# A two-layer local-attention block: the feed-forward's first norm, turns and weight casts placed among the attention's last blocks

### What does this kernel compute?

```python
def _layer(x, wqkv, qs, ksc, wo, lg, lb, w1, b1, w2, b2):
    h = shift_token(x)
    q, k, v = split(h @ wqkv)                 # 8 heads of 64
    q, k = rotary_xpos(l2norm(q) * qs, l2norm(k) * ksc)
    o = local_attention(q, k, v)              # windows of 128, looking one window back
    x = x + o @ wo
    h = shift_token(x)
    mu, var = h.mean(-1), h.var(-1)
    h = (h - mu) / sqrt(var + 1e-05) * lg + lb
    a, g = split(h @ w1 + b1)                 # hidden width 682
    h = a * gelu(g)
    return x + h @ w2 + b2

for l in range(2):
    x = _layer(x, ...)
```

### Which lines change?

`norm_hi` and `norm_full` take the banks to read as an argument, and for group 0 of a layer these are banks 0 and 1. VectorE makes the high and the first low part of `w1` inside `step(NB + 1)`, takes group 0's moments right behind that step, and does `o_lo` of the blocks NB-2 and NB-1 and their `add_rows` in an order of their own among the `w1` low cast, `hn` and `h_full`. TensorE turns `hn` ahead of `step(NB + 3)`, that is of the last block's output projection. ScalarE's Gelu table is touched after `norm_hi` instead of before. `hn`, `h_full` and one half of `h_lo` move to the memory of the rotary tables, for which GpSimd waits for the last group's first `up` result before it writes the next layer's tables.

```diff
--- before.py
+++ after.py
@@ -174,13 +174,15 @@
 
         base[0] = work_base
         h_hi = place("h_hi", [P, 2, DC, GT], F32R)
-        h_lo = place("h_lo", [P, 2, DC, GT], F32R)
+        place("spare", [P, DC, GT])
+        h_lo1 = place("h_lo1", [P, DC, GT], F32R)
         act_hi = place("act_hi", [P, 3, GT], F32R)
         act_lo = place("act_lo", [P, 3, GT], F32R)
-        base[0] = far_at
+        base[0] = rope_at
+        hn = place("hn", [P, GB, D])
         h_full = place("h_full", [P, DC, GT])
-        base[0] = lo_at
-        hn = place("hn", [P, GB, D])
+        h_lo0 = place("h_lo0", [P, DC, GT], F32R)
+        h_lo = (h_lo0, h_lo1)
 
         base[0] = wqkv_at
         f_x1 = place("f_x1", [P, 2, GB, D])
@@ -906,7 +908,7 @@
                         pool.wait_ge(nT_full, 2 * n + c + 1)
                         pool.wait_ge(nT_hi, 2 * n + c + 1)
                         settle(pool)
-                        pool.tensor_tensor(h_lo[:, half, c], h_full[:, c], h_hi[:, half, c], ALU.subtract).then_inc(nT_lo, 1)
+                        pool.tensor_tensor(h_lo[half][:, c], h_full[:, c], h_hi[:, half, c], ALU.subtract).then_inc(nT_lo, 1)
 
                 n0 = lay * NG
 
@@ -968,6 +970,8 @@
                     group(NG // 2 - 1, i, False, last)
                 if not last:
                     scales(lay + 1)
+                    pool.wait_ge(g_ps, FC * (lay * NG + NG - 1) + 1)
+                    settle(pool)
                     for which in tables():
                         table(*which).then_inc(sc_made, 1)
                     pool.wait_ge(hs_moved, moved_in(lay + 1) - 48)
@@ -1383,12 +1387,10 @@
                         step(u * 2 + i, i)
                 for n in range(NB, NB + 4):
                     step(n, n % 2)
-                act.activation(warm[:], warm[:], ACT.Gelu).then_inc(gate_exp, 1)
-
-                def norm_hi(n, half):
+                def norm_hi(n, half, at=6):
                     for c in range(DC):
                         act.wait_ge(nT_ps, 1 + n + 1)
-                        act.activation(h_hi[:, half, c], bank[:, 6 + c], ACT.Identity, bias=ln_gb[:, 1, c:c + 1],
+                        act.activation(h_hi[:, half, c], bank[:, at + c], ACT.Identity, bias=ln_gb[:, 1, c:c + 1],
                                        scale=ln_gb[:, 0, c:c + 1]).then_inc(nT_hi, 1)
 
                 def norm_apply(n, g):
@@ -1420,7 +1422,8 @@
 
                 n0 = lay * NG
                 act.wait_ge(ffn_loaded, 16 * 7 * (lay + 1))
-                norm_hi(n0, 0)
+                norm_hi(n0, 0, 0)
+                act.activation(warm[:], warm[:], ACT.Gelu).then_inc(gate_exp, 1)
 
                 def group(u, i, first, before):
                     g = u * 2 + i
@@ -2080,14 +2083,11 @@
                 with pe.Fori(3, NB // 2) as u:
                     for i in range(2):
                         step(u * 2 + i, i)
-                for n in range(NB, NB + 4):
-                    step(n, n % 2)
-
-                def turn_norm(n):
+                def turn_norm(n, at=6):
                     pe.wait_ge(n_norm, 8 * (n + 1))
                     for c in range(DC):
                         for i in range(GB):
-                            tr = pe.transpose(bank[:, 6 + c, i * P:(i + 1) * P], hn[:, i, c * P:(c + 1) * P], ident[:])
+                            tr = pe.transpose(bank[:, at + c, i * P:(i + 1) * P], hn[:, i, c * P:(c + 1) * P], ident[:])
                     tr.then_inc(nT_ps, 1)
 
                 def up(k, j, half, fresh):
@@ -2106,11 +2106,14 @@
                         for c in range(DC):
                             pe.matmul(to, w1_hi[:, c, cols], h_hi[:, half, c], start=(c == 0), stop=False)
                             pe.matmul(to, w1_lo[:, c, cols], h_hi[:, half, c], start=False, stop=False)
-                            mm = pe.matmul(to, w1_hi[:, c, cols], h_lo[:, half, c], start=False, stop=(c == DC - 1))
+                            mm = pe.matmul(to, w1_hi[:, c, cols], h_lo[half][:, c], start=False, stop=(c == DC - 1))
                         mm.then_inc((g_ps, a_ps)[i], 1)
 
                 n0 = lay * NG
-                turn_norm(n0)
+                for n in range(NB, NB + 3):
+                    step(n, n % 2)
+                turn_norm(n0, 0)
+                step(NB + 3, 1)
 
                 def group(u, i, first):
                     k = lay * NG + u * 2 + i
@@ -2679,6 +2682,9 @@
                         rotations(n - 1, 0)
                         normalise_k(n - 1)
                         sums(n - 1, 0)
+                    if type(n) is int and n == NB + 1:
+                        w1_high()
+                        w1_rest(0)
                     if live(n, 2):
                         hide(n - 2, 7, i)
                         hide(n - 2, 6, i)
@@ -2729,12 +2735,12 @@
                     for b in range(GB):
                         dve.bn_aggr(mv[:, b], bst[:, b].rearrange("p a s -> p (a s)")).then_inc(n_aggr, 1)
 
-                def norm_full(n):
+                def norm_full(n, at=6):
                     dve.wait_ge(nT_lo, 1 + 2 * n)
                     for c in range(DC):
 
                         dve.wait_ge(nT_hi, 2 * n + c + 1)
-                        dve.tensor_scalar(h_full[:, c], bank[:, 6 + c], ln_gb[:, 0, c:c + 1], ln_gb[:, 1, c:c + 1], ALU.mult, ALU.add).then_inc(nT_full, 1)
+                        dve.tensor_scalar(h_full[:, c], bank[:, at + c], ln_gb[:, 0, c:c + 1], ln_gb[:, 1, c:c + 1], ALU.mult, ALU.add).then_inc(nT_full, 1)
 
                 n0 = lay * NG
                 raw_w2 = raw[:, 2, :].rearrange("p (c n) -> p c n", n=D)
@@ -2756,21 +2762,25 @@
                     settle(dve)
                     dve.tensor_tensor(w1_lo[:, c], raw[:, c, 0:W1C], w1_hi[:, c], ALU.subtract).then_inc(ffn_split, 1)
 
+                def w1_high():
+
+                    dve.wait_ge(raw_ffn, 96 * (lay + 1))
+                    for c in range(DC):
+                        dve.tensor_copy(w1_hi[:, c], raw[:, c, 0:W1C]).then_inc(split_hi, 1)
+
                 step(NB, 0)
                 step(NB + 1, 1)
-                step(NB + 2, 0)
                 dve.wait_ge(hs_moved, moved_in(lay) + 48 * GB)
                 settle(dve)
                 norm_stats(n0, 0)
-                dve.wait_ge(raw_ffn, 96 * (lay + 1))
-                for c in range(DC):
-                    dve.tensor_copy(w1_hi[:, c], raw[:, c, 0:W1C]).then_inc(split_hi, 1)
+                o_lo(NB - 2)
+                w1_rest(1)
                 first_apply()
-                w1_rest(0)
-                step(NB + 3, 1)
-                w1_rest(1)
+                add_rows(NB - 2)
+                o_lo(NB - 1)
                 dve.wait_ge(ffn_loaded, 16 * 7 * (lay + 1))
-                norm_full(n0)
+                norm_full(n0, 0)
+                add_rows(NB - 1)
                 for p, c in W2_PARTS:
                     dve.tensor_copy(w2_hi[p, c], raw_w2[p, c]).then_inc(split_hi, 1)
                 dve.wait_ge(split_hi, FIRST + 1 + SPLITS * lay + 4)
```

### Where does the old version spend its time?

How to read it: one execution, slowest core, us unless ns; L and a number is a source line. 1 busy time by engine, 2 the same in 40 slices (tenths; PEclk the granted TensorE clock), 3 DMA queues, 4 the chain that set the end, 5 groups by cost and what they waited for, 6 DMA issues and landing times.

```text
span 1542.2 us, 35890 instructions
## 1 busy us (share of the span) xinstructions
PE 1433.8 (93%) x10499; PEld 1195.9 (78%) x10499; DVE 1151.2 (75%) x3067; ACT 1047.3 (68%) x2678; POOL 791.9 (51%) x971
## 2 busy tenths in 40 slices
PE   8899995899999999959999979999999996899996
PEld 6458883688888888857888868888888885687775
DVE  6763686888888888856556488888888886656564
ACT  4222576788888888854545468888888886355553
POOL 4003266666666666623323556666666663334442
PEclk9999997999999999989999999999999998899998
DMA  5000323200000000002000020000000000111211
GB/s 182 1 1 18 136 94 113 59 7 6 5 5 7 5 5 5 5 8 94 16 23 16 19 66 6 7 5 5 5 5 5 5 5 8 32 37 32 63 33 60
DMA packets 59314, 46.63 MB, mean 30 GB/s; under 512 B 13662, under 2 KB 56002, under 8 KB 59234
## 3 DMA queue, kind: packets, MB, share of 16 engines
q1 hardware_dynamic: 59234, 45.65, 10.0%
HBM read 26.24 MB, written 8.39 MB: 22 GB/s over the span
## 4 chain that ended last, share of the span: by engine, by line
PE 76%; DVE 9%; ACT 6%; issue 4%; POOL 2%; DMA 1%; DVEq 0%; SPq 0%; ACTq 0%; POOLq 0%
PE bank L1993 8%; PE bank L2033 8%; PE bank L1934 7%; PE bank L1952 6%; PE bank L1855 6%; PE bank L1857 6%; PE bank L1856 6%; PE bank L1881 4%; PE bank L2107 3%; PE bank L2108 3%; PE bank L2109 3%; PE bank L1708 2%; DVE act_full L2813 2%; PE bank L1784 1%; PE bank L1717 1%
## 5 line engine op out<-in xcount | busy, mean ns | idle before, releaser
L1286 ACT ACTIVATE prob<-prob,neg_max 128x256 f32<-128x256 f32 x512 | 255.6, 507 | 1.2 <-DVE neg_max L2609 1.1
L850 POOL TENSOR_TENSOR rnorm<-sumsq,neg_half 128x8 f32<-128x8 f32 x128 | 213.5, 1668 | 23.4 <-POOL sumsq L847 22.7
L861 POOL TENSOR_TENSOR qk_cs<-qk_cs 128x512 f32<-128x512 f32 x128 | 181.7, 1420 | 56.0 <-DVE qk_cs L2489 55.7
L1855 PE MATMUL bank<-wqkv_hi,hT_hi 128*128 128x512 f32 x384 | 164.4, 428 | 19.3 <-DVE hT_lo L2471 19.3
L2489 DVE TENSOR_TENSOR qk_cs<-bank,rope 128x1024 f32<-128x1024 f32 x128 | 156.0, 1219 | 0.6 <-ACT qk_sq L1208 0.6
L2107 PE MATMUL bank<-h_hi,w_hi 128*128 128x512 f32 (+1 forms) x352 | 140.8, 400 | 14.5 <-POOL h_lo L909 14.4
L1856 PE MATMUL bank<-wqkv_lo,hT_hi 128*128 128x512 f32 x384 | 152.6, 397 | 0.0
L1857 PE MATMUL bank<-wqkv_hi,hT_lo 128*128 128x512 f32 x384 | 152.5, 397 | 0.0
L1439 ACT ACTIVATE act_hi<-act_full 128x512 fp32r<-128x512 f32 x96 | 60.7, 632 | 135.2 <-DVE act_full L2813 135.2
L1993 PE MATMUL bank<-ident,prob 128*128 128x128 f32 x1024 | 139.5, 280 | 5.1 <-DVE x_sb L2663 4.5
L2813 DVE SCALAR_TENSOR_TENSOR act_full<-bank,b_sb,gelu_sb 128x512 f32<-128x512 f32 x96 | 71.7, 746 | 93.1 <-ACT gelu_sb L1433 58.3
(11 more groups left out here) (291 smaller groups left out, 4166.8 us busy)
## 6 DMA issues: line engine op xcount, KB each, us to landing
x_sb<-in_L_attn_hidden_states SPq DMA_DIRECT2D x8, 512.0 KB, 7.6
x_in<-in_L_attn_hidden_states SPq DMA_DIRECT2D x8, 512.0 KB, 4.9
x_scratch<-x_in SPq DMA_DIRECT2D x8, 512.0 KB, 3.1
f_x<-x_scratch SPq DMA_DIRECT2D x8, 512.0 KB, 4.7
out<-f_y SPq DMA_DIRECT2D x8, 512.0 KB, 3.2
raw<-in_L_ffn_w SPq DMA_DIRECT2D x6, 640.0 KB
hs<-x_sb SPq DMA_DIRECT2D x16, 224.0 KB
hs<-x_sb SPq DMA_DIRECT2D x64, 56.0 KB
```

Of the source, the lines that this page charges most:

```text
L850: pool.tensor_tensor(rnorm[:, part * HEADS:(part + 1) * HEADS], sumsq[:, which * HEADS:(which + 1) * HEADS], neg_half[:, 0:HEADS], ALU.pow ...
L861: pool.tensor_tensor(z, z, other[:, :, ::-1, :], ALU.add).then_inc(z_ready[which], 1)
L1286: act.activation(prob[:, h], prob[:, h], ACT.Exp, bias=neg_max[:, h:h + 1], scale=-1.0, accum_out=psums[:, h:h + 1]).then_inc(exped, 1)
L1855: pe.matmul(bank[:, to], hT_hi[:, c], wqkv_hi[:, c, cols], start=(c == 0), stop=False)
```

### How fast was the old version?

| What | Value |
|---|---|
| median of 3 runs | 1545.32 us (1541.97 to 1547.23) |
| profiled execution: its own time, its span | 1544.35 us, 1542.2 us |
| mean granted TensorE clock | 0.968 |
| TensorE matmul / VectorE / ScalarE / GpSimd busy | 93% / 75% / 68% / 51% |
| chain that ended last | TensorE 76%, VectorE 9%, ScalarE 6% |
| first layer: both `w1` high casts; one of the two `w1` low casts | 1.62 us; 1.59 us |
| first layer: `w2` high casts; `w2` low casts | 2.79 us; 3.75 us |
| first layer, GpSimd: the eight rotary tables of the next layer | 867.28 to 878.63 us |

### Faster or slower?

The kernel now needs 1.7% less time.

| | before | after |
|---|---|---|
| median of 4 runs each | 1544.46 us | 1518.25 us (1517.67 to 1518.66) |
| ratio of the times | | 0.9833, 95% interval 0.9821 to 0.9846 |
| profiled execution: its own time, its span | 1544.35 us, 1542.2 us | 1517.67 us, 1515.7 us |
| mean granted TensorE clock | 0.968 | 0.980 |
| busy: TensorE, VectorE, ScalarE, GpSimd | 1433.8, 1151.2, 1047.3, 791.9 us | 1428.0, 1150.7, 1047.1, 792.2 us |

The kernel is faster by 26.2 us by these medians. Seven further runs of the kernel before, taken later beside the experiments, have a median of 1542.97 us, from which the difference is 24.7 us. VectorE, ScalarE and GpSimd do the same work in the same time. TensorE runs the same number of matmuls in 5.8 us less, as more of them ran at 2.4 GHz; the rest of what went is waiting of TensorE.

The account below looks back on a forecast made before the run. It took a serial chain between attention and feed-forward as the bound, not TensorE's throughput: 12.0 us earlier in the first layer, 24.0 us in both, gives 1521.3; 0.8 us for the clock gives 1520.5 us, range 1514 to 1527.

Parts of the forecast that it names:

- The start of the chain: First layer: moments start right after the last softmax scaling, at 669.83 instead of 677.25, so hn is whole near 678.3.
- What stands behind `hn`: From the turns' start to the first up matmul 6.25 us stay; the last projection, about 1.6 us, fits behind the turns.
- The idle row's name: First layer: TensorE idles 10.73 us before the last projection, behind VectorE's work; the first up matmul comes 12.0 us earlier.
- The casts in the softmax: 3.3 us of casts in a VectorE idle of 3.06 us cost about 0.3 us, which faster turns and closer handovers return.
- The clock step: Feed-forward's first matmuls, behind a second idle of about 3.4 us, may start at either clock level; 0.8 us gain in all.
- the prediction's sum for them without the clock: Both layers: first up matmul 12.0 us earlier in the first, same code in the second, 24.0 us in all, giving 1521.3.
- the stretch from the first moments to the last `hn` row: VectorE, GpSimd's root inside: 8.14 us before; two weight casts move out and little else changes.
- The rotary tables' new wait: GpSimd's wait for the last group's first up result should be met already when GpSimd gets there.
- The way in which it could have ended slower: Turns wait for hn as long as for the low part, tables delay second layer some 15 us: about 1555 us; slower 0.02.

### Why was the prediction right?

The prediction was 1520.5 us (1514 to 1527), and 1518.25 us was measured. The main cause of the gain is that the first feed-forward matmul (`up`) of each layer waits for a serial chain, moments on VectorE, root on GpSimd, normalised rows `hn`, turns on TensorE, then `h_hi`, `h_full` and `h_lo`, and that in the first layer this chain now starts 7.3 us earlier and has 4.9 us less of other work in it: between `hn` and its turns there stood a `w1` low cast, the last block's low part and its projection. By the traces the first up matmul of the first layer moved from 696.55 to 682.13 us. Of these 14.4 us, 2.5 were there ahead of the changed code, which leaves 11.9: 7.3 and 4.9, less 0.3 by which the stretch from the moments to `hn` grew. With only the start of the moments put back behind the output projection of the last block but one, the kernel took 1533.11 us, so 14.9 us of the gain went.

- **The start of the chain was right.** The prediction had the moments follow the last softmax scaling instead of waiting for the next projection's sum, and `hn` whole near 678.3 us. It was whole at 675.83, which is 678.35 on the time axis of the trace before (the 2.52 us by which the trace after runs ahead). The stated sum, 669.83 and 8.14, gives 677.97; the prediction does not say where the 0.3 us between come from (it may be its 0.3 us for the casts in the softmax), and the close agreement is in part luck.
- **What stands behind `hn` was right.** From the turns' start to the first up matmul the prediction kept 6.25 us; the trace after has 675.88 to 682.13, that is 6.25 us, and 6.25 us in the second layer too. The projection of the last block fitted inside, as forecast. With the turns put back behind that projection, the kernel took 1524.34 us, 6.1 us more.
- **The idle row's name was not taken for its price.** TensorE's wait of 10.73 us before the last projection ended on VectorE's low part `oT_lo`. With that low part alone moved ahead of the casts and `hn`, the kernel before fell to 1534.70 us, only 8.3 us less for two such waits, since TensorE then waited 2.66 us for `hn` in the first layer and 1.90 us in the second: behind one name there were two waits. Part of the 8.3 us may be the clock of the start-up (below), as the traces give 6.1 us without it.
- **The casts in the softmax cost what was said.** The prediction had 0.3 us for them, from 3.3 us of casts (its own figures, 1.62 and 1.59 us, give 3.2) in an idle time of 3.06 us. With both `w1` high casts and one low cast in that place, the next mask started 0.4 us later on the time axis of the trace before. Taken out of there again and put behind the moments, they made the kernel 3.7 us slower (1521.93 us), a part of which goes with a longer stretch at 1.2 GHz.
- **The clock step failed.** The prediction took 0.8 us of gain from a better clock at the start of the feed-forward. TensorE's wait ahead of the first up matmul was still 3.6 us, and the granted clock fell to 1.2 GHz there. It was down for 3.4 us of the first layer's feed-forward (682.75 to 686.16; 4.1 us before) and for 5.84 us of the second's (1294.72 to 1300.56), against 3.01 us before. The second layer's first up matmul came 12.8 us earlier on its own account, but 11.7 us were left a few microseconds later. So the clock cost about 1 us there, where the first layer won some 0.3 us. What the clock did give was at another place: before, the second layer's turns ran at 1.2 GHz and took 1.91 us, and 7.05 us lay between their start and the first up matmul; after, it was 1.09 and 6.25 us, 0.8 us less. The two layers gave 12.3 and 11.7 us, 24.0 together; the prediction's sum for them without the clock was 24.0 too, and that these parts cancel to it is luck.
- **One term wasn't in the prediction.** The profiled execution of the kernel before ran at 1.2 GHz from 14.58 to 21.41 us, in code that the change leaves alone, and that of the kernel after at 2.4 GHz; this gave it 2.5 us more and explains why the two spans differ by 26.5 and not 24.0 us. The kernel before with only the last block's low part moved ahead of the casts ran that stretch at 2.4 GHz too, so it belongs to that one execution and not to the change. Seven later runs of the kernel before had a median of 1542.97 us, against which the change is worth 24.7 us; the prediction's sum was 24.8. Their mean granted clock was 0.970 to 0.972, against 0.968 in the profiled execution; whether the start-up is the reason isn't shown. Of the 2.25 us by which the result lies under the forecast, 0.9 are the kernel before itself, whose median was 1545.32 us when the prediction was made and 1544.46 us with a fourth run.
- **A step was wrong in the chain, and two costs cancelled.** The prediction took the stretch from the first moments to the last `hn` row as 8.14 us, since two weight casts leave it and little else changes; it was 8.42. But the second `w1` low cast and a low part of the attention come into it. The root on GpSimd takes 1.04 us alone and took 2.44 us beside VectorE's second `w1` low cast. In the kernel before another operation of the same GpSimd chain paid instead (1.38 us beside the high casts, against 0.24), so the old figure already held such a cost, and the sum came out by luck. With the moments put back behind the output projection of the last block but one, no cast ran beside the chain, and the stretch was 7.0 us.
- **The rotary tables' new wait cost nothing.** GpSimd started the first table of the next layer 0.21 us after the scales before it (852.66 us), and from the first layer's seam to the second layer's drain the distance between the two traces stayed at 14.7 to 14.8 us.

The way in which it could have ended slower, tables and turns both held up, did not occur: TensorE waited 0.60 us for `hn` in the first layer and 1.35 us in the second.

### What carries over to other kernels?

At the seam of two stages, list what the first instruction of the new stage needs, back to its first input, and start that chain when its inputs exist (here blocks 0 to 3 of 32, long done), with the old stage's drain beside it. An idle row names only the last releaser: before pricing it, ask when the next thing in the engine's order could start, since moving `oT_lo` alone, on which a wait of 10.7 us ended in each of two layers, gave 8.3 us. Filling a wait with work on VectorE was not free where it was a wait for GpSimd; a better place for such work here was the softmax, where GpSimd had nothing to do for 7.4 us.

### What did the runs show of the hardware?

- GpSimd's small operations took longer beside VectorE's casts. On 128x4 elements the root took 1.04 us alone, 1.72 us beside the `w1` high casts and 2.44 us beside a `w1` low cast, which ran for 1.59 us; a multiplication took 0.20 us alone and 1.29 us beside VectorE's casts. The Trainium skill, page "SBUF — State Buffer", section "Who interferes with whom", says that a VectorE instruction with two SBUF inputs contends with a GpSimd instruction that reads SBUF, and that casts in a mode with two ports do as well. For the low cast, which has two inputs, the trace agrees: the root beside it started at 670.24 and ended at 672.68, 0.89 us behind the cast's end at 671.79, so nearly all of its 1.04 us of work came after the cast. Beside the two high casts the picture is less plain: with the casts moved behind the moments, the root ended at 671.73, 0.90 us behind the end of the first and only 0.11 us behind that of the second, while in the kernel before an operation of 0.24 us that began during the first ended 0.05 us behind the second. That GpSimd waited for a port was not measured by itself.
- TensorE's granted clock fell after shorter waits than the old 10.7 us one. In the kernel after it was 1.2 GHz from 682.75, behind a wait of 3.61 us, and only after the up matmuls had begun (682.13). Shortening a wait from 5.15 to 3.6 us did not save the clock, and in the second layer the half-clock stretch of the feed-forward became longer, 5.84 us instead of 3.01. Nor did the length of the wait settle it: behind waits of 3.61 and 3.60 us, in the kernel after and with the `w1` casts behind the moments, the first layer's feed-forward had 3.4 and 6.1 us at 1.2 GHz.
- Two executions can differ by 2.5 us in a few microseconds of unchanged code, with the clock the difference that the traces show: 21 matmuls in the 6.83 us from 14.58 us on at 1.2 GHz, 30 at 2.4 GHz.
